# Grouped FFN: the next block's router chain at other tiles of the inner width, the down weights split behind the first tiles

**Profiler page.** How to read it: one execution, slowest core, us unless ns; L and a number is a source line. 1 busy time by engine, 2 the same in 40 slices (tenths; PEclk the granted TensorE clock), 3 DMA queues, 4 the chain that set the end, 5 groups by cost and what they waited for, 6 DMA issues and landing times. The chain is left out here.

```text
span 2498.9 us, 35697 instructions
## 1 busy us (share of the span) xinstructions
PE 2205.1 (88%) x11932; PEld 1672.1 (67%) x11932; DVE 1730.6 (69%) x3391; ACT 1159.0 (46%) x2269; POOL 1167.1 (47%) x1035
## 2 busy tenths in 40 slices
PE   5988969999999999999969889899897989877798
PEld 4776757888888888888857677678332433323587
DVE  6444257677766777777654442577889989899776
ACT  4333135555555555555533332332566555745331
POOL 2122236566665656566312212152267676767241
PEclk8999979999999999999979999899799989989899
DMA  3000010000000000000020000000000000000101
GB/s 106 1 1 1 1 60 1 1 14 1 10 4 12 10 1 1 1 1 1 1 72 1 1 1 1 28 26 3 27 1 0 1 0 1 0 1 0 34 20 34
DMA packets 26169, 30.04 MB, mean 12 GB/s; under 512 B 5745, under 2 KB 23409, under 8 KB 25986
## 3 DMA queue, kind: packets, MB, share of 16 engines
q1 hardware_dynamic: 25986, 27.73, 3.5%
HBM read 25.63 MB, written 2.10 MB: 11 GB/s over the span
## 5 line engine op out<-in xcount | busy, mean ns | idle before, releaser
L2082 POOL TENSOR_TENSOR mamba_state_times_C<-mamba_state,mamba_C_on_all 128x512 f32<-128x512 f32 x256 | 340.4, 1351 | 162.4 <-DVE mamba_state L2546 117.1
L103 POOL TENSOR_TENSOR gffn_hiddenT_lo<-gffn_gate_up,gffn_hiddenT_hi 128x512 fp32r<-128x512 f32 x88 | 114.0, 1296 | 462.8 <-ACT gffn_hiddenT_hi L768 462.8
L1515 POOL TENSOR_SCALAR attn_prob<-attn_prob,attn_inv_row_sum,attn_step_gate 128x256 f32<-128x256 f32 (+7 forms) x256 | 210.6, 824 | 252.7 <-DVE attn_inv_row_sum L1830 250.5
L1741 ACT CAST attn_probT_hi<-banks 128x512 fp32r<-128x512 f32 (+3 forms) x384 | 172.2, 484 | 235.9 <-PE banks L1629 235.9
L2155 PE MATMUL banks<-mamba_state_times_C,all_ident 128*128 128x512 f32 x512 | 273.8, 636 | 7.0 <-POOL mamba_state_times_C L2082 5.6
L103 DVE TENSOR_TENSOR attn_probT_lo<-banks,attn_probT_hi 128x512 fp32r<-128x512 f32 (+3 forms) x384 | 200.0, 548 | 63.1 <-ACT attn_probT_hi L1741 61.9
L1823 DVE TENSOR_REDUCE attn_row_max<-banks 128x1 f32<-128x256 f32 (+7 forms) x256 | 192.0, 750 | 65.8 <-PE banks L1620 62.6
L1733 ACT ACTIVATE attn_prob<-banks,attn_minus_max 128x256 f32<-128x256 f32 (+7 forms) x256 | 192.3, 751 | 39.3 <-DVE attn_minus_max L1825 38.7
L2374 ACT ACTIVATE banks<-mamba_delta,mamba_A 128x512 f32<-128x512 f32 x244 | 168.2, 691 | 66.6 <-DVE mamba_state L2546 64.9
L107 PE MATMUL banks<-attn_probT_hi,attn_v_hi 128*128 128x256 f32 (+1 forms) x640 | 184.3, 288 | 15.5 <-DVE attn_probT_lo L103 15.5
L1629 PE MATMUL banks<-all_ident,attn_prob 128*128 128x128 f32 x1152 | 173.0, 277 | 17.6 <-DVE attn_probT_lo L103 17.6
(11 more groups left out here) (404 smaller groups left out, 6621.2 us busy)
## 6 DMA issues: line engine op xcount, KB each, us to landing
rffn_w<-in_f_w SPq DMA_DIRECT2D x16, 256.0 KB, 2.9
gffn_raw_w<-in_f_gate_proj_w SPq DMA_DIRECT2D x2, 1408.0 KB, 6.6
gffn_raw_w<-in_f_up_proj_w SPq DMA_DIRECT2D x2, 1408.0 KB, 9.5
gffn_raw_w<-in_f_down_proj_w SPq DMA_DIRECT2D x2, 1408.0 KB, 6.4
all_x<-in_x SPq DMA_DIRECT2D x4, 512.0 KB, 11.0
attn_wq<-in_at_wq SPq DMA_DIRECT2D x4, 512.0 KB, 4.0
attn_wo<-in_at_wo SPq DMA_DIRECT2D x4, 512.0 KB, 3.8
rffn_w<-in_f_w SPq DMA_DIRECT2D x16, 128.0 KB, 2.8
```

The costliest lines, as they stand in the source:

```text
L103: return eng.tensor_tensor(lo, value, hi.bitcast(F32), ALU.subtract)
L1515: pl.tensor_scalar(pr, pr, rden[:, n:n + 1], step_gate[:, b, i, h:h + 1], ALU.mult, ALU.mult).then_inc(s_sp, 1)
L1741: act.copy(pT.hi[:, lo:lo + width, i % TB * P:(i % TB + 1) * P], turn[part % 2][:, 0:width * P].rearrange("p (j q) -> p j q", j=width)).th ...
L2082: pl.tensor_tensor(hc[:, g % HCR, :], h[:, g % HR, :], call[:, g // C % 2, :], ALU.mult).then_inc(s_hc, 1)
```

**Old kernel.**

| what | before |
|---|---|
| median of 3 runs | 2501.85 us (2492.83 to 2507.18) |
| profiled execution: its own time, its span | 2500.69 us, 2498.9 us |
| busy share of the span: TensorE, VectorE, ScalarE, GpSimd | 88%, 69%, 46%, 47% |
| grouped FFN, first stage: last hidden tile split at | 302 us |
| grouped FFN, second stage: first and last own GpSimd work | 1262 and 1561 us |
| first silu-times-up product of blocks 0, 1, 2 (first stage) | 45.58, 122.19, 193.59 us |
| TensorE's waits for the normalised tokens, first stage: total, times, longest | 16.0 us, 3, 13.7 us (the longest is the start) |
| distance of two tiles in block 3, which has no router beside it | mostly 3.45 us |

**Task.**

```python
scores = softmax(x @ gate_w.T)                       # 64 experts
topk_w, topk_idx = top_k(scores, 8)
flat = w_e[:, inv_map]; scalar = flat.sum(-1)        # 8 groups of 8
soft = softmax(where(flat == 0, NEG_INF, flat), -1)
xg = x[:, None, :] + einsum('ngi,ghi->ngh', soft, mask_up_w)
g = einsum('ngh,gih->ngi', xg, gate_proj_w)
u = einsum('ngh,gih->ngi', xg, up_proj_w)
d = einsum('ngi,ghi->ngh', silu(g) * u, down_proj_w)
y = einsum('ng,ngh->nh', scalar, d)                  # x = x + 0.5 * y
```

**Modification.** The steps of the next block's router are set at other tiles by one table per engine. VectorE's and ScalarE's first steps (statistics and normalisation) move to the end of the block before; the last step moves to the first tile of the block that uses it. The residual is added behind the first silu-times-up product of the next block. The scalar product of tile 0 moves behind the gate matmuls of tile 1. The down weights are loaded into the other raw buffer and split at tile 1 (high, ScalarE) and tile 2 (low, VectorE). The fills move to other tiles, and gate and up of the first two tiles are made apart.

```diff
-                sp.wait_ge(s_wd, 1)
-                sp.dma_start(raw[0].rearrange("p (m d) -> p m d", m=M), w["down_proj_w"].rearrange("(m p) d -> p m d", p=P)).then_inc(s_w[W_DOWN], 16)
+                sp.wait_ge(s_wd, 2)
+                sp.dma_start(raw[1].rearrange("p (m d) -> p m d", m=M), w["down_proj_w"].rearrange("(m p) d -> p m d", p=P)).then_inc(s_w[W_DOWN], 16)
...
-            FILL_BANKS = (6, 7, 3, 5, 7, 7, 7, 7)
+            FILL_BANKS = (6, 7, 5, 6, 7, 7, 7, 7)
+            RAW_END = 2 * KD * R // BLK
...
             ROUTER_STEPS = 11
+            PE_STEPS = {1: 2, 2: 3, 3: 4, 6: 6, 7: 7, 10: 9}
+            ACT_STEPS = {1: 2, 2: 3, 3: 4, 6: 6, 7: 7, 10: 9}
+            DVE_STEPS = {1: 2, 3: 4, 4: 5, 7: 7, 8: 8, 10: 9}
+            FILL_AT = {1: 4, 2: 5, 3: 6, 4: 7}
...
-                            pe.wait_ge(s_a, n * M + M)
-                            pe.wait_ge(s_al, n * M + M)
                             pe.wait_ge(s_wd, 3)
                             if n > 0:
                                 pe.wait_ge(s_x, n * TB)
+                        if t == 1:
+                            pe.wait_ge(s_a, n * M + M)
                         if t >= 2:
                             pe.wait_ge(s_x, n * TB + t - 1)
                         for m in range(M):
+                            if t == 0 and m in (0, M - 1):
+                                pe.wait_ge(s_al, n * M + (M if m else M - 1))
                             ins = matmul_split(pe, bank[:, 0:D], aT[:, m, t * P:(t + 1) * P], wdown[:, m, :],
                                                m == 0, m == M - 1)
                         ins.then_inc(s_y, 1)
 
-                def gate_up_of_x(n, m):
-
+                def of_x(n, m, wt, bank, read):
                     i = n * M + m
-                    for wt, bank, read in ((wgate, pG[i % 2], s_si), (wup, pU[i % 2], s_m)):
-                        if i >= 2:
-                            pe.wait_ge(read, i - 1)
-                        for k in range(KD):
-                            matmul_split(pe, bank[:, :], wt[:, k, m * P:(m + 1) * P], xs[:, n % 2, k, :], k == 0, False)
+                    if i >= 2:
+                        pe.wait_ge(read, i - 1)
+                    for k in range(KD):
+                        matmul_split(pe, bank[i % 2], wt[:, k, m * P:(m + 1) * P], xs[:, n % 2, k, :], k == 0, False)
+
+                def gate_of_x(n, m):
+                    of_x(n, m, wgate, pG, s_si)
+
+                def up_of_x(n, m):
+                    of_x(n, m, wup, pU, s_m)
+
+                def scalars(n, m):
+                    if m == 0:
+                        pe.wait_ge(s_sd, n + 1)
+                        if n > 0:
+                            pe.wait_ge(s_x, n * TB)
+                    else:
+                        pe.wait_ge(s_a, n * M + m)
+                    pe.matmul(pS[:, :], spread[:, m * P:(m + 1) * P], partsT[:, n % 2, :], start=True,
+                              stop=True).then_inc(s_s, 1)
...
                 def experts(n):
                     for m in range(M):
                         i = n * M + m
-                        rows = slice(m * P, (m + 1) * P)
                         if i >= 2:
-                            gate_up_of_x(n, m)
+                            gate_of_x(n, m)
+                        if m == 1 and n > 0:
+                            scalars(n, 0)
+                        if i >= 2:
+                            up_of_x(n, m)
                         if m == 0:
                             pe.wait_ge(s_sa[0], n + 1)
                         if i == 0:
...
                             pe.wait_ge(s_cl, 8)
                         of_mask(n, m, 0, pG[i % 2], s_g)
                         of_mask(n, m, 1, pU[i % 2], s_u)
-                        if m == 0 and n > 0:
-                            down(n - 1)
+                        if m > 0 or n == 0:
+                            scalars(n, m)
                         if m == 0:
-                            pe.wait_ge(s_sd, n + 1)
-                        if m > 0:
-                            pe.wait_ge(s_a, i)
-                        elif n > 0:
-                            pe.wait_ge(s_x, n * TB)
-                        pe.matmul(pS[:, :], spread[:, rows], partsT[:, n % 2, :], start=True, stop=True).then_inc(s_s, 1)
-                        if n + 1 < NBLK and m < ROUTER_STEPS:
-                            router_pe(pe, n + 1, m, False)
-                        if i == 0:
-                            router_pe(pe, 0, ROUTER_STEPS - 1, True)
-                        if i < 4:
-                            fill(4 + i)
-
-                for step in range(ROUTER_STEPS - 1):
+                            router_pe(pe, n, ROUTER_STEPS - 1, n == 0)
+                            if n > 0:
+                                down(n - 1)
+                        if n + 1 < NBLK and m in PE_STEPS:
+                            router_pe(pe, n + 1, PE_STEPS[m], False)
+                        if n == 0 and m in FILL_AT:
+                            fill(FILL_AT[m])
...
+                for step in (2, 3, 4):
                     router_pe(pe, 0, step, True)
-                    if step == 4:
-                        fill(0)
-                        fill(1)
-                    if step == 7:
-                        fill(2)
-                        fill(3)
-                        gate_up_of_x(0, 0)
-                pe.wait_ge(s_cl, 4)
-                gate_up_of_x(0, 1)
+                fill(0)
+                fill(1)
+                gate_of_x(0, 0)
+                gate_of_x(0, 1)
...
-                        if i == 1:
+                        if i == RAW_END // 2:
                             act.wait_ge(s_wd, 3)
                         if m >= 1:
                             hidden_hi(i - 1)
-                        if n + 1 < NBLK and m < ROUTER_STEPS:
-                            router_act(act, n + 1, m, False)
-                        if i < 4:
-                            fill_hi(4 + i)
+                        if n + 1 < NBLK and m in ACT_STEPS:
+                            router_act(act, n + 1, ACT_STEPS[m], False)
+                        if n == 0 and m in FILL_AT:
+                            fill_hi(FILL_AT[m])
+                        if i == 1:
+                            cut("down")
                     hidden_hi(n * M + M - 1)
+                    if n + 2 < NBLK:
+                        router_act(act, n + 2, 0, False)
...
+                router_act(act, 0, 9, True)
+                router_act(act, 1, 0, False)
...
+                        if m == 0:
+                            router_dve(dve, n, ROUTER_STEPS - 1, n == 0)
+                            if n > 0:
+                                residual(n - 1)
                         dve.wait_ge(s_s, i + 1)
                         dve.tensor_tensor(hidden, hidden, pS[:, :], ALU.mult).then_inc(s_a, 1)
-                        if n + 1 < NBLK and m < ROUTER_STEPS:
-                            router_dve(dve, n + 1, m, False)
-                        if i == 0:
-                            router_dve(dve, 0, ROUTER_STEPS - 1, True)
-                        if i < 4:
-                            fill_lo(4 + i)
+                        if n + 1 < NBLK and m in DVE_STEPS:
+                            router_dve(dve, n + 1, DVE_STEPS[m], False)
+                        if n == 0 and m in FILL_AT:
+                            fill_lo(FILL_AT[m])
+                        if i == 2:
+                            cut_rest("down", 2)
+                    if n + 2 < NBLK:
+                        router_dve(dve, n + 2, 0, False)
+                        router_dve(dve, n + 2, 1, False)
+
+                def residual(n):
                     for t in range(TB):
                         dve.wait_ge(s_y, n * TB + t + 1)
                         xt = x[:, n * TB + t, :]
                         dve.tensor_tensor(xt, xt, (pY, pS)[t % 2][:, 0:D], ALU.add).then_inc(s_x, 1)
...
+                fill_lo(3)
+                router_dve(dve, 0, 9, True)
+                router_dve(dve, 1, 0, False)
+                router_dve(dve, 1, 1, False)
                 for n in range(NBLK):
                     experts(n)
```

More of the change, by code:

```diff
@@ L428, in grouped_ffn @@
                     "up": (raw[1].rearrange("p (k r) -> p k r", k=KD), wup, W_UP),
-                    "down": (raw[0].rearrange("p (m d) -> p m d", m=M), wdown, W_DOWN)}
+                    "down": (raw[1].rearrange("p (m d) -> p m d", m=M), wdown, W_DOWN)}
             def own_columns(wm, k):
@@ L467, in _ @@
                     take_rest(pl, own_columns(wmask.lo, k), twice(k), own_columns(wmask.hi, k)).then_inc(s_ml, 1)
+                pl.wait_ge(norm.s_xn, 1)
                 pl.memset(spread[:, :], 0.0).then_inc(s_sp, 1)
@@ L474, in _ @@
                                      base=-G * part, channel_multiplier=1).then_inc(s_sp, 1)
-                pl.wait_ge(s_wd, 3)
                 for n in range(NBLK):
```

(80 more changed lines are left out.)

**Forecast.** Inside a block TensorE was taken to bound the pace, broken by the next block's router chain. Three blocks' 19 us plus 5 us net at the start gave 24 us per stage, 48 us in two: 2455 us, range 2424 to 2488.

**After the run.** New time over old: 0.9739, so faster.

The changed kernel takes 2434.52 us (median, 2430.10 to 2439.52), the kernel before beside it 2499.81 us: a ratio of 0.9739 (95% interval 0.9702 to 0.9776), 65.3 us less. The profiled execution spans 2429.4 us.

A forecast was written before the change was run, and what follows sets the result against it.

The forecast's parts named there:

- The waits for the choice and the softmax go, the long steps stay: Blocks: one more tile before TensorE's use relieves waits of about 2.4 and 2.8 us; VectorE's 4.0 us step isn't shortened.
- What is left per block: Each block: 2.5 us of wait at the scalar product and 1.5 us of slow clock remain, a gain of 6.5 us.
- A slower stretch behind each wait: TensorE in blocks: after 2.44 us of waiting, 512-column matmuls went from about 0.39 to 0.63 us; block 1's clock was 0.95.
- Block 0 gains as the others, and 5 us net at the start: Each stage: 6.5 us in each of three blocks, 19 us, plus 5 us net from the first block's start.
- The waits of 2.7 and 1.1 us: First block: TensorE's waits on the mask products, which the change was to remove.
- 3.1 had been forecast: Start: moving down-weight splitting away takes 3.1 us off it, part of the 5 us net.
- Normalisation under the down product: Blocks: normalisation moves under the down products, named beside the extra tile; no separate size given.
- The way to be slower: Start stalls of 10 us per stage, waits merely moving to the scalar product: about 2515 us; slower by over 0.5%: 0.05.

**Why the prediction was right, and which of its terms were mis-sized.**

It forecast 2455 us by a gain of 48 us. The kernel took 2434.52 us, 65.3 us less than before: the direction and the mechanism in the blocks held, the time lies in the range, the gain was a third larger. What the start would gain, and by what, it had wrong.

**The main cause** of the measured gain is the distance between VectorE's two long router steps (the choice of the experts, and the softmax over the groups with its split into two parts) and TensorE's use of them. With the router's steps put back alone at their old tiles, TensorE again waited about 2.45 us for the choice and 2.8 us for the split softmax in blocks 1 and 2, the granted clock there was 0.95 instead of 1.00 (0.97 in one of the four blocks), and these blocks took 68.7 to 69.0 us instead of 62.3 to 63.9: 24.7 of the 30.4 us that blocks 1 and 2 gained in both stages. Of the 24.7 us, 15.0 are idle time of TensorE and 9.6 its matmuls' longer times. By time the reversal cost about 24 us (ratio to the kernel before 0.9834 against 0.9739). In three variants that kept the new tiles and changed only the start and block 0, ten of the twelve such blocks took 62.3 us and two 63.9.

**The second cause** is the start of each stage. The first split hidden tile (GpSimd's first low half) comes 11.2 and 11.0 us earlier in the two stages. With three points put back together (the down weights split ahead of the tiles, GpSimd's matrix written during the first normalisation, no function tables loaded by hand) 11.3 and 10.3 us of that were lost, and the ratio rose to 0.9809, about 17 us.

Point by point:

- *The waits for the choice and the softmax go, the long steps stay.* Right. VectorE still needed 3.85 us from the hidden product to the choice (4.0 forecast), and TensorE waited 0.27 us there instead of 2.44.
- *What is left per block: 2.5 us of wait at the scalar product and 1.5 us of slow clock, so a gain of 6.5.* The sum itself is off: the terms that it names, 2.4, 2.8 and 0.8 us of waits and 3.6 of clock, come to 9.6 us, and less 4.0 that is 5.6 us per block, 44 us in all and not 48. The place of the remaining wait was right and the sizes were too large: 1.9 us of wait per block, and of slow clock some 1.6 us in one of the four blocks 1 and 2 and none in the other three. Their gain was 9.1 us in block 1 and 4.4 and 7.8 in block 2, 7.6 on average.
- *A slower stretch behind each wait.* Nearly so. In blocks 0 to 2 of both stages of the kernel before, 11 of the 12 waits of 2.4 to 2.8 us were followed by matmuls at 0.63 us instead of 0.39, one was not. In the changed kernel the waits of 1.62 us were followed by such a stretch two times of six in both stages together, one of them in block 2 of the first stage:

```profile
213.60 0.39 PE L700 MATMUL banks<-gffn_scalar_partsT,gffn_group_to_rows 128*128 128x512 bf16 x1 [1.62 <-DVE gffn_gate_up L877]
...
215.82 0.63 PE L107 MATMUL banks<-gffn_xs_hi,gffn_gate_w_hi 128*128 128x512 f32 x1
```

  The other wait of this kind in blocks 1 and 2 of that stage left them at 0.39. What decides it for the same wait in the same code isn't known, so the clock's part of the gain is less sure than the part of the waits.
- *Block 0 gains as the others, and 5 us net at the start.* This step failed in its parts, and it is luck that their sum of 11.5 us per stage is near the 13.9 measured. Block 0 gained 2.8 us and not 6.5, the start 11 us and not 5. The waits of 2.7 and 1.1 us that were to go (the second stands at the scalar product and not at a mask product) were replaced: in its first block the changed kernel's TensorE waits 3.7 and 1.6 us at the scalar product and 2.2 us for another mask product. Of the start's 11 us, 4.8 and 5.1 were lost when the down split alone was put ahead of the tiles again, where 3.1 had been forecast. And two edits were left out of the sum: GpSimd writes its matrix behind the first normalisation, and ScalarE's tables are loaded while it would wait. TensorE's wait for the first tokens fell from 13.7 to 8.9 us in the first stage and from 11.4 to 7.3 in the second. With GpSimd's matrix alone put back beside the normalisation, the wait was 13.7 and 8.4 us and the first split hidden tile came 4.9 and 1.0 us later; with the tables and the down split put back as well, it was 13.9 and 11.4.
- *The end.* No gain was forecast. The first matmul of the last down product no longer waits for the last tile's low half, only for that of the tile before: TensorE was idle 3.7 us ahead of it before and 2.2 us after, and the rows show what follows, first the kernel before and then the changed one:

```profile
302.37 0.55 PE L107 MATMUL banks<-gffn_down_w_hi,gffn_hiddenT_hi 128*128 128x256 f32 x1 [3.71 <-issue]
302.73 0.41 PE L108 MATMUL banks<-gffn_down_w_lo,gffn_hiddenT_hi 128*128 128x256 f32 x1
```

```profile
273.35 0.36 PE L107 MATMUL banks<-gffn_down_w_hi,gffn_hiddenT_hi 128*128 128x256 f32 x1 [2.17 <-POOL gffn_hiddenT_lo L103]
273.54 0.28 PE L108 MATMUL banks<-gffn_down_w_lo,gffn_hiddenT_hi 128*128 128x256 f32 x1
```

  The stretch from the last low half to the next stage is 2.9 and 3.0 us shorter, in part by clock: among the variants, all with the new order, it took 17.2 us at a clock of 1.00 and 18.7 at 0.91; in the kernel before it took 20.0 at 0.91. So about 1.4 us per stage are the order.
- *Normalisation under the down product.* The forecast named it as a second part of the gain; it is a condition of the first. Put back alone behind tile 0 it cost about 14 us (ratio 0.9794 against 0.9739, with intervals that overlap a little), since the tokens are now turned at tile 1 and came 2.6 us late; put back together with the old tiles it cost nothing more than these alone (ratio 0.9818 against 0.9834).
- *The way to be slower: a stalled start, and the waits merely move to the scalar product.* The waits did move there (6 of them, 9.1 us in the first stage, one of 3.7 at the start), but without the one at the start they are 5.4 us, a third of the 15.7 us that the choice and the softmax had held up in blocks 0 to 2. The start became 11 us shorter and not 10 longer.

Open: ScalarE's tables, the places of the mask products, the order of residual and scalar product around tile 0, the separate making of gate and up for the first two tiles and the last down product's wait were not put back alone. Some 6 us of blocks 1 and 2, some 12 us up to block 1 and the 5.9 us of the end, over both stages, are left for them and for the clock. The clock alone moved block 0 of the first stage between 68.6 us (at 1.00) and 73.4 us (at 0.93) in two profiles in which TensorE was idle there for 3.9 and 3.8 us, and whose kernels differ only in GpSimd's wait at the start.

**What to carry to other kernels.**

When a side chain runs beside a tiled loop, compare the time of its step on the slower engine, with that engine's share of a tile, with the tile's pace: here a step of 4.0 us and 1.4 us of tile work didn't fit into 3.45 us, and giving the consumer one more tile removed most of the wait without making anything shorter. Count such a wait with what comes behind it: with the old tiles a block had 3.8 us more idle time and was 6.6 us longer, the rest being matmuls at the lower clock. And read each small edit of a start: here a wait added on GpSimd, for which nobody waited, brought the first hidden tile forward by 4.9 and 1.0 us, though the whole time with and without it can't be told apart (ratios 0.9739 and 0.9749).

**What the runs showed of the hardware.**

VectorE's four normalising instructions (128x256 each, fp32, input and output in SBUF) took 1.51 us with GpSimd idle but for the first 0.4 us, and 5.30 and 6.38 us beside GpSimd's memset and selects, ending within 0.15 us of GpSimd's last one whether VectorE began at 8.38 or at 7.30 us. In the slowest case each of the four took 1.6 to 1.7 us instead of 0.40, a little more than one of GpSimd's selects (1.40 us). The Trainium skill, "SBUF — State Buffer", section "Who interferes with whom", says that a VectorE instruction in a mode that uses two ports and a GpSimd instruction shut each other out of a shared pair of ports for a whole instruction, and counts `tensor_scalar`, the operation here, among those that can enter such a mode. The trace agrees with that, though it doesn't show the mode; and in it the earlier start on VectorE gained nothing.

A switch of ScalarE's function table cost 1.28 us for the load: the load began 0.02 us after the end of the cast ahead of it, and the next instruction began 1.29 us after the load did (24.16 to 25.45). The Trainium skill, "ScalarE: Activation LUTs", section "What ACT_TABLE_LOAD costs", gives about 1.28 us for the load and 1.38 us more for a drain; the load agrees, and in the rows here a switch costs the load alone.
